# A graph network of six layers: ring positions loaded one packed register per block, and bias work placed elsewhere

### Which function is being tuned?

```python
def _sage_layer(x, src, dst, Wl, bl, Wr):
    msg = x[src]
    ssum = segment_sum(msg, dst)
    deg = segment_sum(ones, dst)
    mean = ssum / clip(deg, 1.0)[:, None]
    return mean @ Wl + bl + x @ Wr
def _graph_conv(x, W, b, src, dst, norm_src, norm_dst, act):
    h = x @ W
    m = h[src] * norm_src[:, None]
    out = segment_sum(m, dst) * norm_dst[:, None] + b
    return relu(out) if act else out
h = relu(layernorm(x))
x = x + sage3(relu(sage2(relu(sage1(h)))))
h = relu(layernorm(x))
x = x + gcn3(relu(gcn2(relu(gcn1(h)))))
```

### What does the change do?

The two ring positions of a block are packed into one word of 20 bits when the table is made. The stage that loads positions now runs for every block and loads one register, which is then masked and shifted into two. In SAGE1 and SAGE2 VectorE's list is reordered: the split stands between the two ring additions and the one-hots after them. In SAGE3 the group steps `l_invert` and `l_scale` come one place earlier. On SyncE the twelve small bias copies of a SAGE layer (and, in SAGE3, nine larger ones) are issued at the store of block 191 in place of after the last. On VectorE `cut_bias` runs before `make_keys` in place of after it.

```diff
@@ -31,6 +31,7 @@
 WIN = WP * RPP
 RING = 8
 RINGP = RING * P
+RING_BITS = 10
 BEHIND, AHEAD = 2, 3
 SPAN = (BEHIND + 1 + AHEAD) * RPP
 GB = -(-TILES // P)
@@ -51,6 +52,7 @@
 EPS = 1e-5
 GT = 4
 assert BLOCKS % UN == 0 and ET % GT == 0 and E % ROW == 0 and TILES * P >= EXTRAS and N < 1 << SRC_BITS and P == 1 << P_BITS
+assert RINGP == 1 << RING_BITS and PAIR == 2
 assert WIN <= 512 and ROW - 1 + P + WIN <= WIDE and RING >= BEHIND + AHEAD + 3
 
 
@@ -200,6 +202,7 @@
         slot_src = sb("slot_src", [P, TILES], I32)
         slot_place = sb("slot_place", [P, TILES])
         ring_at = sb("ring_at", [1, GB * P], I32)
+        ring_pair = sb("ring_pair", [1, BLOCKS], I32)
         inv_deg = sb("inv_deg", [P, COLS])
         norm_dst = sb("norm_dst", [P, COLS])
         norm_src = sb("norm_src", [P, COLS])
@@ -517,6 +520,8 @@
 
                 def store(t, k, r, b, u):
                     store_rows(ph, t, k, r, b)
+                    if ph in SAGES and isinstance(b, int) and b == BLOCKS - 5:
+                        place_bias(ph)
 
                 if ph == SAGE3:
                     stages = [(18, load), (4, keep), (8, other), (0, store)]
@@ -527,8 +532,6 @@
                 else:
                     stages = [(11, load), (0, store)]
                 for_ring(sp, stages)
-                if ph in SAGES:
-                    place_bias(ph)
 
             def general_layer(ph):
                 layer_stored(ph)
@@ -935,6 +938,9 @@
                 dve.tensor_copy(start_row[:, :], bank[2][0:1, :]).then_inc(s_start_sb, 1)
                 settle()
                 step(dve.tensor_scalar(ring_at[:, :], ring_at[:, :], 2, RINGP - 1, ALU.logical_shift_right, ALU.bitwise_and))
+                by_tile = ring_at[:, 0:TILES].rearrange("p (b j) -> p b j", j=PAIR)
+                step(dve.tensor_scalar(by_tile[:, :, 1], by_tile[:, :, 1], RING_BITS, None, ALU.logical_shift_left))
+                step(dve.tensor_tensor(ring_pair[:, :], by_tile[:, :, 0], by_tile[:, :, 1], ALU.bitwise_or))
 
                 dve.wait_ge(s_chksum, 1)
                 step(dve.tensor_copy(counts3[:, 0:3], bank[1][0:1, 0:3]))
@@ -1253,7 +1259,6 @@
             def layer(ph):
                 n_layer = LAYERS.index(ph)
                 ring_starts = {}
-                first_slot = 7 if ph == SAGE3 else 4
 
                 def onehots(t, k, r, b, u):
                     dve.wait_ge(s["summed"], before("summed", ph, t, k))
@@ -1270,13 +1275,10 @@
 
                 def load_starts(t, k, r, b, u):
 
-                    blocks = 2 if isinstance(b, int) else RING
-                    if (r - first_slot) % blocks == 0 or isinstance(b, int) and b == 0:
-                        _, values = nc.values_load_multi_w_load_instructions(
-                            ring_at[0:1, bass.ds(b * PAIR, blocks * PAIR)], engines=[dve.engine], min_val=0, max_val=RINGP - 1,
-                            skip_runtime_bounds_check_because="the table is masked to the ring's columns when it is made")
-                        for n in range(blocks):
-                            ring_starts[(r + n) % RING] = values[n * PAIR:(n + 1) * PAIR]
+                    _, (both,) = nc.values_load_multi_w_load_instructions(
+                        ring_pair[0:1, bass.ds(b, 1)], engines=[dve.engine], min_val=0, max_val=(RINGP << RING_BITS) - 1,
+                        skip_runtime_bounds_check_because="both halves of the word are masked to the ring's columns when it is made")
+                    ring_starts[r] = (both & (RINGP - 1), both >> RING_BITS)
 
                 def add_first(t, k, r, b, u):
 
@@ -1348,17 +1350,17 @@
 
                 if ph == SAGE3:
                     stages = [(7, load_starts), (6, fold_margin), (7, add_first), (1, l_differ), (9, onehots), (1, l_square), (7, add_second),
-                              (1, l_add(0)), (3, l_combine), (1, l_add(1)), (2, l_residual), (0, l_invert), (2, l_statistics), (0, l_scale),
+                              (1, l_add(0)), (3, l_combine), (1, l_add(1)), (0, l_invert), (2, l_residual), (0, l_scale), (2, l_statistics),
                               (0, l_shift)]
                 else:
                     stages = [(4, load_starts), (3, fold_margin), (5, split_slots)]
                     if ph in SAGES:
-                        stages.insert(0, (6, onehots))
-                    if ph in SAGES:
-                        stages.append((0, l_combine))
-                    if ph == GCN3:
-                        stages.append((0, l_last_sum))
-                    stages += [(4, add_first), (4, add_second)] if ph in SAGES else [(4, add_first), (6, onehots), (4, add_second)]
+                        stages = [(4, load_starts), (3, fold_margin), (4, add_first), (5, split_slots), (4, add_second), (6, onehots),
+                                  (0, l_combine)]
+                    else:
+                        if ph == GCN3:
+                            stages.append((0, l_last_sum))
+                        stages += [(4, add_first), (6, onehots), (4, add_second)]
                 if ph not in SPLIT:
                     stages = [a for a in stages if a[1] is not split_slots]
                 for_ring(dve, stages)
@@ -1415,8 +1417,8 @@
             begin()
             find_rows()
             check_edges()
+            cut_bias()
             make_keys()
-            cut_bias()
             steps_before = count[0]
 
             def fast():
```

### What did one profiled run look like?

How to read it: one execution, slowest core, us unless ns; L and a number is a source line. 1 busy time by engine, 2 the same in 40 slices (tenths; PEclk the granted TensorE clock), 3 DMA queues, 4 the chain that set the end, 5 groups by cost and what they waited for, 6 DMA issues and landing times.

```text
span 4741.2 us, 130343 instructions
## 1 busy us (share of the span) xinstructions
PE 3878.4 (82%) x25907; PEld 3179.6 (67%) x25907; DVE 3914.1 (83%) x10417; ACT 3352.6 (71%) x9803; POOL 2491.9 (53%) x2380
## 2 busy tenths in 40 slices
PE   0056668999989999988888888599998999888888
PEld 0011117999979999966666666477776777766666
DVE  6999998888878888877877887677886778788888
ACT  0046768899979998967777777577776777666666
POOL 2000005666656666644444444277776777677776
PEclk9995558999999999999999998799999999999999
DMA  2047665666656666657777777678886888799998
GB/s 64 0 155 224 219 225 185 202 201 201 201 164 201 202 202 200 201 174 239 243 238 238 236 236 233 205 243 249 252 248 210 249 248 251 226 296 315 315 312 284
DMA packets 594773, 1041.47 MB, mean 220 GB/s; under 512 B 127956, under 2 KB 129684, under 8 KB 594699
## 3 DMA queue, kind: packets, MB, share of 16 engines
q1 hardware_dynamic: 518283, 883.84, 56.0%
q0 software_dynamic: 76416, 156.83, 14.0%
HBM read 628.11 MB, written 412.67 MB: 220 GB/s over the span
## 4 chain that ended last, share of the span: by engine, by line
DVE 26%; PE 21%; issue 20%; ACT 11%; DVEq 8%; DMA 7%; POOL 3%; ACTq 2%; SPq 1%; POOLq 0%
PE bank L1551 8%; DVE ring L1301 5%; DVEq L1275 4%; DVE bn L1173 4%; DMA slot_rows<-h_b,idx_four 4%; ACT part L677 3%; PE bank L1558 3%; POOL slot_rows L627 3%; DMA slot_rows<-h_a,idx_four 3%; PE bank L1567 3%; DVE onehot L1261 3%; ACT result L701 2%; DVE xt_sb L1037 2%; ACT ring L738 2%; PE bank L1583 2%
## 5 line engine op out<-in xcount | busy, mean ns | idle before, releaser
L627 POOL DMA_INDIRECT slot_rows<-h_a,idx_four x1176 | 1221.9, 1039 | 1612.4 <-issue 1124.6
L627 POOL DMA_INDIRECT slot_rows<-h_b,idx_four x1176 | 1244.6, 1058 | 589.1 <-issue 511.7
L1301 DVE TENSOR_TENSOR ring<-ring,bank 128x368 f32 x2352 | 1250.5, 532 | 294.6 <-ACT ring L738 90.8
L677 ACT ACTIVATE part<-bank,inv_deg 128x128 f32<-128x128 f32 x2352 | 675.0, 376 | 312.1 <-PE bank L1558 288.1
L1261 DVE TENSOR_SCALAR onehot<-cst,slot_place 128x368 fp32r<-128x368 f32 x2352 | 887.6, 419 | 6.9 <-issue 3.7
L1583 PE MATMUL bank<-cst,x_rows 128*128 128x128 f32 x4704 | 719.5, 277 | 85.7 <-DMA x_rows<-h_b 60.1
L1565 PE MATMUL bank<-onehot,slot_hi 128*128 128x368 f32 x1960 | 738.3, 377 | 19.3 <-issue 9.7
L738 ACT COPY ring<-bank 128x512 f32<-128x512 f32 x1176 | 719.2, 612 | 40.0 <-PE bank L1583 40.0
L1551 PEld LDWEIGHTS bank<-w_l,ring 128*128 128x128 f32 x4704 | 622.4, 196 | 127.3 <-issue 91.9
L1551 PE MATMUL bank<-w_l,ring 128*128 128x128 f32 x4704 | 644.2, 281 | 51.2 <-DVE ring L1313 30.3
L1551 PE MATMUL bank<-w_g,ring 128*128 128x128 f32 x4704 | 686.0, 289 | 0.0
(11 more groups left out here) (172 smaller groups left out, 4627.4 us busy)
## 6 DMA issues: line engine op xcount, KB each, us to landing
h_a<-result SPq DMA_DIRECT2D x588, 256.0 KB
x_rows<-h_a SPq DMA_DIRECT2D x588, 256.0 KB
h_b<-result SPq DMA_DIRECT2D x588, 256.0 KB
x_rows<-h_b SPq DMA_DIRECT2D x588, 256.0 KB
res_rows<-x SPq DMA_DIRECT2D x198, 256.0 KB
res_rows<-residual SPq DMA_DIRECT2D x196, 256.0 KB
out<-result SPq DMA_DIRECT2D x195, 256.0 KB
keys<-x SPq DMA_DIRECT2D x192, 256.0 KB, 3.9
```

The lines of the kernel that those rows point to most:

```text
L627: pool.indirect_dma_start(slot_rows[k][:, j, :], None, H_IN[ph][:, :], bass.IndirectOffsetOnAxis(ap=idx_four[r // UN][:, k * PAIR + j:k * ...
L677: last_op = act.activation(part[k][:, at], prod[k % 2][:, at], ACT.Copy, scale=factor[:, bass.ds(b * RPP + i, 1)])
L1301: return dve.tensor_tensor(at, at, slot_banks(ph, k)[j][:, 0:WIN].rearrange("d (i p) -> d i p", i=RPP), ALU.add)
```

### How fast was the old version?

| | before |
|---|---|
| median of three runs | 4746.63 us |
| profiled execution's own time | 4742.96 us |
| its span in the trace | 4741.2 us |
| PE busy | 3878.4 us (82%) |
| VectorE (DVE) busy | 3914.1 us (83%) |
| ScalarE (ACT) busy | 3352.6 us (71%) |
| GpSimd (POOL) busy | 2491.9 us (53%) |
| data moved by DMA | 1041.47 MB, mean 220 GB/s |
| in the chain that ended last | DVE 26%, PE 21%, issue 20%, ACT 11%, DVE's sequencer 8%, DMA 7% |
| of which register loads (line 1275) | 4% of the span |
| SAGE3, 2450 to 3000 us | DVE busy 440.97 us of 550, ACT 401.77 us, PE 449.10 us, DMA share 0.74 |
| SAGE3, first ring additions of two blocks in a row | at 2213.36 and 2217.00 us |

### What happened to the run time?

The edit saved 3.2% of the run time.

The kernel after takes 4599.57 us (median of four runs, 4593.23 to 4602.17) against 4748.45 us before: ratio 0.9682, 95% interval 0.9665 to 0.9699, so 149 us less, 3.1% by the two medians. The profiled execution has a span of 4595.6 us.

What follows compares the result with a forecast made beforehand. It took VectorE's register load to set SAGE3's turns, TensorE to bound SAGE1 and SAGE2, and gathers to hold up GCN. Terms 115 + 10 + 15 + 12 + 5 = 157 us gave 4590 us, 8 in 10 between 4500 and 4720.

Steps and rivals of the forecast that it cites:

- SAGE3: forecast 115 us: Third SAGE layer, set by VectorE: one register per block in place of sixteen per turn saves 5 us x 23 turns = 115 us.
- 5 us per turn: Saving given to each SAGE3 turn of 39.7 us; 5 and not 10, with DMA 74% and ScalarE 73% busy.
- a load of 0.34 us: SAGE3: the shortest recorded load, about 0.34 us, would hide under the normalisation statistics or the addition VectorE still works on.
- SAGE1 and SAGE2: forecast 10 us: TensorE is busy 485 of 500 us there, so load and split between the ring additions give about 10 us together.
- GCN: forecast 15 us: GCN layers wait for gathers too; of 1.4 us x 72 turns = 100 us of loads, 15 us is counted.
- Bias cutting: forecast 12 us: At the start, cutting the biases moves from after the keys into an 18 us wait for gathered edges: about 12 us.
- Bias placing: forecast 5 us: Bias placed before a layer's last stores takes SyncE's issues off three layer boundaries: about 5 us.
- The rival for the other side: The 5.9 us load belongs to the first load after the jump back, stays, and spreads to five layers; slower: 0.09.
- 4810 us: The rival's time: stall stays in SAGE3, 1 us more per turn in 120 turns elsewhere, less the other gains.
- 4705 us: The rival's time without its second half: the SAGE3 stall stays but does not spread to other layers; still faster.

### Why was the prediction right, and where its terms were not?

**The main cause.** The kernel before loaded sixteen registers at the top of each SAGE3 turn, in 6.1 us, with VectorE idle behind it. It took so long because those words began at byte 56 of every 64 of the table, which is no multiple of 16, and the traffic of SAGE3 adds to such a load. With only the table moved by two words, the load took 1.3 us, the SAGE3 turn fell from 39.7 to 34.8 us, and the whole kernel from 4745.6 to 4635.1 us. With the words displaced by 8 bytes in SAGE1 and SAGE2 instead, the load there rose from 1.1 to 4.1 us and the kernel took 209 us more. The change removes this load by reading one packed register per block: alone it gave 94.5 us. The reordering with the bias work moved and the sixteen registers kept gave 81 us; the two overlap, and together they give 149 us.

A part of the cost of the long load went by way of TensorE's clock, which the forecast did not look at. TensorE around one such load, and three stretches around it, in the kernel before:

```profile
2204.71 1.05 PE L1551 MATMUL bank<-w_l,ring 128*128 128x128 f32 x8
...
2213.95 2.82 PE L1567 MATMUL bank<-onehot,slot_rows 128*128 128x368 f32 x4 [6.64 <-DVE ring L1301]
2216.57 1.91 PE L1551 MATMUL bank<-w_l,ring 128*128 128x128 f32 x8
...
2220.71 1.40 PE L1567 MATMUL bank<-onehot,slot_rows 128*128 128x368 f32 x4
...
2204.00:2210.00 6.00, 3.31 (x24) 2.70 (x22) 2.01 (x9) 6.00 (x19) 2.36 (x3) 0.99 0.84 228
2210.00:2220.00 10.00, 6.05 (x20) 4.74 (x21) 6.57 (x17) 2.44 (x6) 2.05 (x2) 0.50 0.67 229
2220.00:2244.00 24.00, 22.89 (x156) 19.46 (x156) 22.35 (x73) 20.17 (x59) 11.24 (x12) 1.00 0.71 227
```

TensorE idles 6.64 us until VectorE's ring addition, the granted clock falls from 2.4 to 1.2 GHz (1.00 to 0.50) meanwhile, and the first matmuls afterwards take twice as long (2.82 against 1.40 us for the same four). Such a fall came in each of 22 turns before the change and in 13 of 22 turns after it; over the SAGE3 loop the granted clock went from 0.91 to 0.97, with the moved table to 0.98. In the trace of the kernel after, the nine turns at 1.00 took 35.6 us in the mean and the twelve at 0.95 took 36.4; by that slope about 1 us of the 3.5 us gained per turn came by way of the clock. This is an estimate, and no run separates the two.

**SAGE3: forecast 115 us, measured 80.** The step that failed is the size of "5 us per turn"; the whole change gave 3.5. The packed load alone shortened the SAGE3 loop by 46 us, 2.0 us per turn, in an execution 9 us over the median of its kernel. The forecast let a load of 0.34 us hide under the statistics. In SAGE3 a load of one register takes 0.59 us in the median, and the unpacking and the waits follow it before the ring addition; the eight loads of a turn together take 5.1 us, hardly less than the 6.1 us of the one before. With the packed load alone VectorE idles 4.3 us per turn ahead of the ring additions, where it idled 7.5 before (3.6 with the whole change). The other 34 us (25 to 34, given those 9 us) came from an edit that the forecast counted as nothing in SAGE3: the inversion and the scale one place earlier, ahead of the residual and the statistics. VectorE's work stayed about the same (728 us busy in the loop before, 739 after); the sequencer, no longer held at the shift until the scale is done, reaches the next load about when the statistics end instead of after them. With sixteen registers kept, the changed orders still shortened the SAGE3 loop by 27 us (883.3 against 910.8).

**SAGE1 and SAGE2: forecast 10 us, measured 21.** TensorE bounds them, as the forecast said, but the term was too small: before the change TensorE idled 14 us of the 601 us of the SAGE1 loop, after it 5 of 591, with the same 586 to 587 us busy. A turn of 26.1 us went to 25.7 us with the packed load alone, to 25.6 us with one load of two unpacked registers per block, and to 25.5 us in SAGE1 with the reordering alone; all together gave no more than one.

**GCN: forecast 15 us, measured 18 in the three loops**, of which 14 in GCN3 and none in GCN1. The long loads are gone from every turn (1.4 us each, from multiples of 16 bytes) and GCN1 is as long as before, so there they cost nothing. That waits for gathers hid them is the forecast's reason; no run tests it.

**Bias cutting: forecast 12 us, measured 11.** The start is 11.0 us shorter, and the cutting lies in the wait for the gathered edges; the keys begin 0.9 us later.

**Bias placing: forecast 5 us, measured 12 between the SAGE layers and to GCN1.** With the packed load alone these three stretches together stayed as they were (214.7 us against 213.9); with sixteen registers kept and all the rest of the change they took 204.5 us, against 201.6 with the whole change. So the gain belongs mostly to the rest of the change. In the trace of the kernel before, SyncE issues the twelve copies after SAGE3's last stores in 8.6 us, and the larger ones follow. The order of the lists acts in these stretches too, and no run separates the two.

**The rival for the other side** said that the long load belongs to the first load after the jump back and would stay. It does not: after the change that load takes 0.62 us in SAGE3 in the median, and sixteen registers at the same place took 1.3 us once the table was moved. The longer loop bodies (237 recorded instructions in a SAGE3 turn of VectorE against 215) brought no such stall into any layer. Its time of 4810 us was also added up wrongly: 4705 us and 1 us on each of 120 turns make 4825.

So the direction and the main mechanism were right, but that the time came out within 10 us of the forecast was luck, as errors cancelled: 35 us too much for SAGE3 and 1 for the cutting; 11 too little for SAGE1 and SAGE2, 7 for the placing, 3 each for GCN and for the rest. Why the load was long, its place in the table, the forecast did not see, though the trace of the kernel before held it: ahead of the SAGE3 loop four registers from byte 0 took 0.35 us and from bytes 8, 24 and 40 took 0.96 us.

### What carries over to other kernels?

When one load of many registers takes several times as long as the same load elsewhere in the kernel, look first at where its words begin: two words of padding gave 111 us here, more than packing the words did. A register load on the engine's own sequencer was hidden here only where the sequencer was ahead of the engine, so put steps that wait for a fresh result before the long work of the turn, not after it. When an engine's stall makes TensorE wait, look at the granted clock as well: the stall can cost more than its length. The aligned load together with the new orders was not tried; each alone is measured.

### What did the runs show of the hardware?

- The time of a register load from SBUF depends on where its words begin. Sixteen registers from byte 32 of each 64 bytes of the table: 1.10 us; from byte 40 in the same layers: 4.06 us, 254 ns each. One register takes 0.31 us there and two 0.54 us, so 230 ns for one more read. Four registers take 0.34 to 0.35 us from multiples of 16 bytes and 0.96 to 0.98 us from bytes 8, 24 and 40. This fits words that are read four at a time when they begin at a multiple of 16 bytes and one at a time otherwise; two words, wherever they began, cost two reads. The groups of four are an inference from these durations, and bytes are counted from the start of the table.
- The Trainium skill, page "Runtime: NRT & Kernel Launch", section "Instruction fetch mechanics", gives about 200 ns per register for a TENSOR_LOAD, even in bulk; the page speaks of register loads from HBM, and these are from SBUF. By that figure sixteen would cost an estimated 3.2 us. The displaced load is nearer to it (254 ns each); the aligned one, at 69 ns each, is not, and here the measurement decides.
- Not aligned, the load also grows with other traffic: 6.1 us in SAGE3 against 4.1 us when displaced in SAGE1, and 4.6 us in SAGE3 once the residual's store was cut to one partition. A single register takes 0.59 us in SAGE3 against 0.31 us in SAGE1. The share of busy DMA engines alone does not order them: with all sixteen-register loads aligned they take 1.1 us in SAGE1 (DMA share 0.66), 1.3 in SAGE3 (0.85), 1.5 in GCN1 (0.81) and 1.2 in GCN3 (0.94), all in one trace. Which traffic it is stays open.
- TensorE's granted clock fell from 2.4 to 1.2 GHz (1.00 to 0.50) in every SAGE3 turn of the kernel before, while or just after TensorE idled 5.2 to 7.6 us behind the long load, and in every SAGE1 turn with displaced words, where it had idled 2.7 to 3.0 us. While it was low, the same four matmuls took 2.82 us in place of 1.40.
